# Routing weights by way of DRAM, their product with the attention output on GpSimd, expert products in four banks

## The edit

The transposed weights (16 rows in fp32, one transpose for both sequences) are copied to SBUF, stored to DRAM and loaded back, each partition reading all rows. GpSimd multiplies them with the attention output, one sequence in one instruction. The four groups of spreading products, the selector matrix and VectorE's multiplications are gone. The bank that was `ps_wide` is now `ps_out[1]`, and the two output banks also hold five of a pair's 16 expert products (2, 3, 6, 7 and 14).

```diff
-        weight = sb("weight", [P, 2, E])
-        weight16 = sb("weight16", [P, 2, P], fp16)
-        weightT = sb("weightT", [P, 2, S], fp16)
+        weight = sb("weight", [P, P])
+        weightT = sb("weightT", [2 * E, S])
+        weight_rows = nc.dram_tensor("weight_rows", [2 * E, S], fp32, kind="Internal").ap()
+        wide_weight = sb("wide_weight", [P, 2, E, S])
...
-        ps_out = pb("ps_out", [P, C])
-        ps_wide = pb("ps_wide", [P, HE, S])
+        ps_out = [pb(f"ps_out{t}", [P, C]) for t in range(2)]
...
+        wide_open = [p[:, 0:D3] for p in ps_out]
+        product_banks = (narrow + wide_open) * 2 + narrow + tall + [narrow[1], narrow[0], wide_open[0], narrow[1]]
+
+        had_bank = [13, 15, 14, None] + list(range(6)) + [None, None, 9, 8, None, 12]
...
+                if A_ is not None:
+                    done, stored = kept(A_.done), kept(16 * A_.done)
+                    sp.wait_ge(weightT_copied, done)
+                    sp.dma_start(weight_rows, weightT[:]).then_inc(rows_stored, 16)
+                    sp.wait_ge(rows_stored, stored)
+                    sp.dma_start(wide_weight[:].rearrange("p t e s -> p (t e s)"),
+                                 weight_rows.rearrange("(o r) s -> o (r s)", o=1).broadcast_to([P, 2 * E * S]))\
+                      .then_inc(wide_in, 16)
...
+            def weigh(O, t):
+                if t == 0:
+                    pool.wait_ge(ao_copied, O.done)
+                    pool.wait_ge(wide_in, kept(16 * O.done))
+                after(pool, ao_split[t], O.before)
+                pool.tensor_tensor(out=ao_e[:, t, :, :], in0=wide_weight[:, t, :, :],
+                                   in1=aoT[:, t:t + 1, :].broadcast_to([P, E, S]), op=ALU.mult)\
+                    .then_inc(ao_e_ready[t], 1)
...
+                if O is not None:
+                    weigh(O, 0)
+                    weigh(O, 1)
...
-                after(act, ao_e_ready[3], A_.before)
+                after(act, ao_e_ready[1], A_.before)
                 act.wait_ge(ao_ready, A_.done)
+                act.activation(weightT[:], ps_attn[0:2 * E, 2 * S:3 * S], ACT.Copy).then_inc(weightT_copied, 1)
                 act.activation(aoT[:].rearrange("p t s -> p (t s)"), ps_attn[:, 0:2 * S], ACT.Copy)\
                    .then_inc(ao_copied, 1)
-                act.activation(weightT[:].rearrange("p t s -> p (t s)"), ps_attn[:, 2 * S:4 * S], ACT.Copy)\
-                   .then_inc(weightT_copied, 1)
...
             def weighted_high(O, t):
-                act.wait_ge(ao_e_ready[2 * t + 1], O.done)
+                after(act, out_ready[t], O.before)
+                act.wait_ge(ao_e_ready[t], O.done)
...
-                dve.scalar_tensor_tensor(out=weight[:], in0=wexp[:, A_.slot, :, :], scalar=SA,
-                                         in1=wide(inv_w2[:], E), op0=ALU.mult, op1=ALU.mult)
-                steps.mark(dve.scalar_tensor_tensor(out=weight16[:, :, 0:E], in0=wexp[:, A_.slot, :, :], scalar=SA,
-                                                    in1=wide(inv_w2[:], E), op0=ALU.mult, op1=ALU.mult))
-                steps.wait()
-                dve.tensor_tensor(out=weight16[:, :, E:2 * E], in0=weight[:], in1=weight16[:, :, 0:E],
-                                  op=ALU.subtract).then_inc(weight_ready, 1)
+                dve.scalar_tensor_tensor(out=weight[:, 0:2 * E].rearrange("p (t e) -> p t e", t=2),
+                                         in0=wexp[:, A_.slot, :, :], scalar=SA, in1=wide(inv_w2[:], E),
+                                         op0=ALU.mult, op1=ALU.mult).then_inc(weight_ready, 1)
                 assert steps.count == WEIGHT_STEPS
-
-            def weigh(O, t, h):
-                if t == 0 and h == 0:
-                    dve.wait_ge(ao_copied, O.done)
-                dve.wait_ge(wide_ready[2 * t + h], O.done)
-                dve.tensor_tensor(out=ao_e[:, t, h * HE:(h + 1) * HE, :], in0=ps_wide[:],
-                                  in1=aoT[:, t:t + 1, :].broadcast_to([P, HE, S]), op=ALU.mult)\
-                   .then_inc(ao_e_ready[2 * t + h], 1)
...
-                if i < 2:
+                if i < 3:
                     after(pe, taken[had_bank[i]], Q.before)
+                elif i == 3:
+                    if O is not None:
+                        after(pe, y_ready[1], O.before)
+                elif i == 14:
+                    if O is not None:
+                        pe.wait_ge(y_ready[0], O.done)
+                    else:
+                        pe.wait_ge(taken[6], Q.done)
...
-                for t in range(2):
-                    pe.matmul(ps_attn[:, t * S:(t + 1) * S], qkv[:, A_.slot, t, 2 * D:D3], p2T[:, t, :],
-                              start=True, stop=True)
-                    last = pe.matmul(ps_attn[:, (2 + t) * S:(3 + t) * S], weight16[:, t, :], ident16[:], start=True,
-                                     stop=True)
+                pe.transpose(ps_attn[:, 2 * S:3 * S], weight[:], ident[:])
+                for t in range(2):
+                    last = pe.matmul(ps_attn[:, t * S:(t + 1) * S], qkv[:, A_.slot, t, 2 * D:D3], p2T[:, t, :],
+                                     start=True, stop=True)
                 last.then_inc(ao_ready, 1)
 
-            def widen_weights(O, t, h):
-                if t == 0 and h == 0:
-                    after(pe, y_ready[1], O.before)
-                    if is_first(O):
-                        pe.wait_ge(selectors_ready, 1)
-                    pe.wait_ge(weightT_copied, O.done)
-                else:
-                    pe.wait_ge(ao_e_ready[2 * t + h - 1], O.done)
-                for k in range(HE):
-                    last = pe.matmul(ps_wide[:, k, :], own_row[:, h * HE + k, :], weightT[:, t, :], start=True,
-                                     stop=True)
-                last.then_inc(wide_ready[2 * t + h], 1)
-
-            def out_expert(O, j, bits):
+            def out_expert(O, Q, j, bits):
                 t, e = divmod(j, E)
-                psum = ps_out[:] if t == 0 else ps_wide[:].rearrange("p e s -> p (e s)")
+                psum = ps_out[t][:]
                 if e == 0:
                     if is_first(O):
                         pe.wait_ge(wo_split, E // 2)
-                    if t == 0:
-                        after(pe, y_ready[0], O.before)
+                    if Q is not None:
+                        pe.wait_ge(taken[6 + t], Q.done)
+                    else:
+                        after(pe, y_ready[t], O.before)
...
-                run(widen_weights, O, 0, 0)
                 q(0, 1)
                 run(hidden, F)
                 run(attention_scores, A_)
-                run(widen_weights, O, 0, 1)
                 q(2, 3)
                 run(scores, F)
                 if is_first(F):
                     squares_of_columns()
-                run(widen_weights, O, 1, 0)
                 q(4)
                 run(transpose_p2, A_)
                 q(5)
-                run(widen_weights, O, 1, 1)
```

More of the change, by code:

```diff
@@ L80, in routed_ffn_kernel @@
         ident = sb("ident", [P, P])
-        ident16 = sb("ident16", [P, P], fp16)
         ones = sb("ones", [P, P])
@@ L107, in routed_ffn_kernel @@
         ones16 = sb("ones16", [P, P], fp16)
-        own_row = sb("own_row", [P, E, P], fp16)
         zeros16 = sb("zeros16", [P, D3], fp16)
@@ L186, in routed_ffn_kernel @@
         ps_qkv = [pb(f"ps_qkv{i}", [P, 512]) for i in range(2)]
-        ps_out = pb("ps_out", [P, C])
-        ps_wide = pb("ps_wide", [P, HE, S])
+        ps_out = [pb(f"ps_out{t}", [P, C]) for t in range(2)]
         tall = [p[:].rearrange("p c s -> p (c s)")[:, 0:D3] for p in ps_tall]
         narrow = [p[:, 0:D3] for p in ps_qkv]
-        product_banks = narrow * 5 + tall + narrow * 2
-        had_bank = [14, 15] + list(range(8)) + [None, None, 8, 9, 12, 13]
+        wide_open = [p[:, 0:D3] for p in ps_out]
+        product_banks = (narrow + wide_open) * 2 + narrow + tall + [narrow[1], narrow[0], wide_open[0], narrow[1]]
+        had_bank = [13, 15, 14, None] + list(range(6)) + [None, None, 9, 8, None, 12]
         W1_in = sem("W1_in")
@@ L207, in routed_ffn_kernel @@
         ident_ready = sem("ident_ready")
-        selectors_ready = sem("selectors_ready")
+        weights_zeroed = sem("weights_zeroed")
         consts_ready = sem("consts_ready")
@@ L255, in routed_ffn_kernel @@
         size_ready = sem("size_ready")
-        ROUTE_STEPS, WEIGHT_STEPS = 15, 3
+        ROUTE_STEPS, WEIGHT_STEPS = 15, 2
         routed = sems("routed", ROUTE_STEPS)
@@ L279, in routed_ffn_kernel @@
         weightT_copied = sem("weightT_copied")
-        wide_ready = sems("wide_ready", 4)
-        ao_e_ready = sems("ao_e_ready", 4)
+        rows_stored = sem("rows_stored")
+        wide_in = sem("wide_in")
+        ao_e_ready = sems("ao_e_ready", 2)
         ao_hi_ready = sems("ao_hi_ready", 2)
@@ L330, in _, with kept @@
```

(31 more changed lines are left out.)

## What the kernel has to compute

```python
x = hidden_states.reshape(b * t, c)
logits = xn @ sn - jax.nn.sigmoid(gates)
...
q = jnp.einsum('tc,ecd,te->td', x, q_proj, m)      # k and v alike
...
attn_out = jnp.einsum('bqk,bkd->bqd', attn, vh).reshape(b * t, D)
final = jnp.einsum('td,edc,te->tc', attn_out, o_proj, m * routing_weights)
```

## Where the time went without the edit

| what | value |
| --- | --- |
| median time | 1270.88 us |
| profiled execution | 1274.02 us, its span 1272.2 us |
| mean granted TensorE clock | 0.982 |
| TensorE (PE) busy | 1189.9 us, 94% |
| VectorE (DVE) busy | 757.8 us, 60% |
| ScalarE (ACT) busy | 385.8 us, 30% |
| GpSimd (POOL) busy | 112.1 us, 9% |
| DMA | 59.52 MB, mean 47 GB/s |
| chain that ended last | PE 87%, DVE 8%, issue 3%, ACT 1%, POOL 1% |

### Its profile

The page is one execution under the profiler, slowest core; times in us unless marked ns, Lnnn a source line. Parts: engine busy times, 40 slices in busy tenths (PEclk is TensorE's granted clock), DMA queues, the critical chain, the costliest instruction groups (busy, mean ns, idle before and its releaser), DMA issues.

```text
span 1272.2 us, 23965 instructions
## 1 busy us (share of the span) xinstructions
PE 1189.9 (94%) x8443; PEld 765.8 (60%) x8443; DVE 757.8 (60%) x2031; ACT 385.8 (30%) x943; POOL 112.1 (9%) x231
## 2 busy tenths in 40 slices
PE   4888998989999999889999999999999999999987
PEld 3566565656666656556666666666666666656543
DVE  5557646665655665665765655655556566566443
ACT  4333223233323223332332323322233222332111
POOL 2110011110001110110111110001100111000000
PEclk9989999999999989999999999999999999999997
DMA  7510111011111101111111101111011100110000
GB/s 192 166 35 2 51 43 43 26 52 49 41 49 49 43 15 49 49 43 48 49 49 49 49 8 49 41 49 49 8 49 41 49 28 29 49 41 33 33 33 35
DMA packets 42114, 59.52 MB, mean 47 GB/s; under 512 B 3680, under 2 KB 16480, under 8 KB 42080
## 3 DMA queue, kind: packets, MB, share of 16 engines
q1 hardware_dynamic: 42080, 59.05, 14.2%
HBM read 42.26 MB, written 16.78 MB: 46 GB/s over the span
## 4 chain that ended last, share of the span: by engine, by line
PE 87%; DVE 8%; issue 3%; ACT 1%; POOL 1%; DMA 0%; DVEq 0%; POOLq 0%; ACTq 0%
PE ps_qkv L1048 15%; PE ps_qkv L1049 15%; PE ps_qkv L1050 15%; PE ps_out L1115 9%; PE ps_wide L1115 7%; PE ps_tall L1000 5%; PE ps_front L981 3%; PE ps_tall L970 2%; DVE qkv L675 2%; PE ps_wide L1095 2%; PE ps_attn L1080 1%; PE ps_attn L1059 1%; PE ps_tall L1048 1%; PE ps_tall L1049 1%; PE ps_tall L1050 1%
## 5 line engine op out<-in xcount | busy, mean ns | idle before, releaser
L675 DVE SCALAR_TENSOR_TENSOR qkv<-ps_qkv,mask_share,qkv 128x384 f32<-128x384 f32 x384 | 236.6, 616 | 294.9 <-PE ps_qkv L1051 282.8
L1048 PE MATMUL ps_qkv<-w_hi,pool_hl 128*128 128x384 f16 x1184 | 389.9, 329 | 16.0 <-DVE qkv L675 9.9
L1049 PE MATMUL ps_qkv<-w_lo,pool_hl 128*128 128x384 f16 x1184 | 390.0, 329 | 0.0
L1050 PE MATMUL ps_qkv<-w_hi,pool_hl 128*128 128x384 f16 x1184 | 389.5, 329 | 0.0
L1048 PEld LDWEIGHTS ps_qkv<-w_hi,pool_hl 128*128 128x128 f16 x1184 | 116.8, 99 | 97.4 <-issue 27.3
L1050 PEld LDWEIGHTS ps_qkv<-w_hi,pool_hl 128*128 128x128 f16 x1184 | 116.8, 99 | 78.9 <-issue 3.4
L1049 PEld LDWEIGHTS ps_qkv<-w_lo,pool_hl 128*128 128x128 f16 x1184 | 116.5, 98 | 65.7 <-issue 2.2
L526 ACT ACTIVATE rexp<-gated 128x16 f32<-128x16 f32 x32 | 6.9, 216 | 357.2 <-DVE gated L840 357.2
L410 POOL TENSOR_TENSOR sq_half<-pool_sq 128x256 f32<-128x256 f32 x64 | 46.5, 726 | 727.1 <-ACT pool_sq L518 727.1
L522 ACT ACTIVATE ao_hi<-ao_e 128x1024 f16<-128x1024 f32 x64 | 67.2, 1050 | 104.5 <-DVE ao_e L742 104.5
L742 DVE TENSOR_TENSOR ao_e<-ps_wide,aoT 128x512 f32<-128x512 f32 x128 | 87.3, 682 | 4.5 <-PE ps_wide L1095 4.5
(11 more groups left out here) (182 smaller groups left out, 1843.6 us busy)
## 6 DMA issues: line engine op xcount, KB each, us to landing
x_sb<-in_x_dram SPq DMA_DIRECT2D x32, 512.0 KB, 3.7
xo_sb<-in_x_dram SPq DMA_DIRECT2D x32, 512.0 KB, 4.3
out_dram<-xo_sb SPq DMA_DIRECT2D x64, 256.0 KB, 2.0
w_raw<-in_L_ffn_q_proj_dram SPq DMA_DIRECT2D x8, 256.0 KB, 4.4
w_raw<-in_L_ffn_k_proj_dram SPq DMA_DIRECT2D x8, 256.0 KB, 4.6
w_raw<-in_L_ffn_v_proj_dram SPq DMA_DIRECT2D x8, 256.0 KB, 5.3
wo_raw<-in_L_ffn_o_proj_dram SPq DMA_DIRECT2D x8, 256.0 KB, 5.7
W_raw<-in_L_cond_W_dram SPq DMA_DIRECT2D x1, 256.0 KB, 3.7
```

What stands on the lines that cost most here:

```text
L675: dve.scalar_tensor_tensor(out=qkv[:, Q.slot, t, :], in0=product_banks[i], scalar=mask_share[:, Q.slot, t, e:e + 1], in1=qkv[:, Q.slot, t, :],
L1048: pe.matmul(psum, hi[:, c, :], w_hi[:, e, c, :], start=(c == 0), stop=False)
L1049: pe.matmul(psum, hi[:, c, :], w_lo[:, e, c, :], start=False, stop=False)
L1050: pe.matmul(psum, lo[:, c, :], w_hi[:, e, c, :], start=False, stop=(c == NC - 1))
```

## Forecast, written ahead of the run

The prediction took TensorE, busy 94% of the span, to bound the kernel. It summed 28 us (spreading products), 13 (handshake) and 12 (bank waits) to 53 us, from 1270.9 to 1218 us, with a range of 1190 to 1248 us.

## Measured

The kernel now needs 3.8% less time.

The changed kernel takes 1221.55 us (median of four runs, 1219.79 to 1222.46) against 1269.59 us for the kernel before on the same chip: a ratio of 0.9619, 95% interval 0.9599 to 0.9639, or 48 us less. The profiled execution has a span of 1217.9 us.

The account below looks back on a forecast made before the run.

Parts of the forecast that it names:

- the sum of 53 us: Whole kernel: 28 us from spreading products, 13 from the handshake and 12 from bank waits, taken off 1270.9 us.
- The products: TensorE's 512 products that spread the routing weights: removing 128 groups of four, 0.22 us each, gains about 28 us.
- The handshake over the one wide bank: TensorE waited 13.0 us for VectorE's product at the single wide bank; all 13 us were counted as gained.
- The expert products in four banks in place of two: TensorE's waits of 9.9 and 7.7 us for VectorE to empty a bank: 12 of these 17.6 us gained.
- other chains take part back: Chains between TensorE, ScalarE and VectorE take back some gain, as fewer products are left to cover them; no size given.
- VectorE's 87.3 us of multiplications: VectorE loses 87.3 us of multiplications; named beside the bank waits, with no separate term in the sum.
- The added work off the path: GpSimd's products, 2.9 us each (186 us over 64), and a DMA round trip of 8 to 10 us should stay off the path.
- The way to a slower kernel: Late round trip and GpSimd products hold ScalarE, then TensorE: 3 us in 32 pairs, 96 us, 1314 us; slower, chance 0.08.
- The small transposes: On TensorE, two half-precision products a pair go and one full-precision transpose comes, so they nearly cancel.

## Afterwards

### Why the time fell, and which steps of the prediction held

The kernel fell from 1269.6 to 1221.6 us, 48 us, where 1218 us with a range of 1190 to 1248 us was forecast. The time and the bound (TensorE, busy 94% before and after) were right, but that the sum of 53 us came out near the measured 48 is luck: two of its terms were some 12 us too large each, and one of 13 to 15 us was missing.

The main cause is that the routing weights no longer pass through TensorE and VectorE. Two halves of it cost about the same. With the 512 spreading products put back on TensorE (two banks for the experts, nobody waiting for them) the kernel took 1249.2 us in place of 1233.7, about 16 us. With the multiplication put back on VectorE as well it took 1263.2 us, 14 us more; with that alone put back into the changed kernel, 1236.2 in place of 1221.6 us, 13 to 15 us. The banks are third: with the expert products back in two banks the changed kernel took 1233.7 us, 10 to 12 us more.

- **The products, forecast 28 us, measured 16.** This step failed in its size. It took the 0.22 us that four of them take in the chain of waits, for all 128 groups. Each group did take 0.22 to 0.24 us when put back, but the kernel grew by little more than half of the sum. Part of it is shown: where TensorE would stand for something else, a group fills the stop, and the waits for banks fell by 4.6 us when the products came back (TensorE's idle time by 7.7 us). The busy time grew by 19.0 us in the profiled execution, not by 28, at a mean granted clock of 0.986 against 0.982, which is worth an estimate of at most 5 us; the rest of the gap stays open.
- **The handshake over the one wide bank, forecast 13 us, measured 1 to 2 us, within the measurement.** This step failed. TensorE did wait 13.0 us for VectorE's product, in the kernel before and in the one with the handshake put back. But the same kernel without it (1263.2 against 1264.4 us) waited 9.0 us more for banks. By these waits VectorE was late either way, and TensorE met that at the next thing that it needed from it.
- **The expert products in four banks in place of two, forecast to gain 12 of 17.6 us of waits, measured 10 to 12.** This held, though no working stood behind the 12. The forecast that other chains take part back held too: 30.6 us of waits vanished, and waits for the router's mask (7.1 to 16.8 us) and for the exponentials (6.1 and 4.9 us, not listed before) took 20.7 us of them.
- **VectorE's 87.3 us of multiplications, forecast to count only through the banks, measured 13 to 15 us with two banks or four.** This is the term that was missing from the sum. Part of it is order, not load: VectorE made the second product late in the slot, ScalarE stood 2.95 us before the high parts, and behind them in its program order was the copy that TensorE's pooling needs. With that copy moved ahead of them, VectorE still multiplying, TensorE's wait for it went from 7.2 to 0.5 us and the kernel from 1236.2 to 1228.4 us (4 us only by the ratios to the kernel before, with overlapping intervals). GpSimd takes 2.37 us for what VectorE does in two times 0.68 us, and the kernel is faster all the same: it begins as soon as the slot before has its mask, and in the slot looked at both products were made by 624.0 us, 4.7 us before ScalarE came to the first high parts. The other 7 to 9 us stay open. The granted clock bears on them: it was 0.972 to 0.976 with VectorE multiplying, 0.972 to 0.978 with the copy moved as well, and 0.979 to 0.980 in the changed kernel, and with VectorE multiplying TensorE was busy 6.8 us longer over the same products. VectorE's multiplications at an earlier place in its order were not tried.
- **The added work off the path.** This held, but for a few microseconds. GpSimd was estimated at 2.9 us a product and took 2.37 us; the round trip was estimated at 8 to 10 us and took some 6.1 us, and the rows lay ready 9.5 us before GpSimd read them. The way to a slower kernel, a late round trip that holds ScalarE, did not come: ScalarE waited for GpSimd once, 8.3 us, for the last pair. Once, near 1145 us, GpSimd's products held back VectorE's steps towards the mask (two of them took 4.3 us more than usual, shown below), and TensorE stood 1.0 us for the mask.
- **The small transposes, forecast to cancel nearly.** With products, multiplication, handshake and two banks back, and only the DMA, the small transposes and VectorE's small steps left of the change, the kernel took 1264.4 us against 1270.5, ratio 0.9949 (0.9927 to 0.9972). So some 6 us of gain (3 to 9 by the interval) lie in these, or in what the products of constants that stood in for the spreading ones cost less than the real ones. The trace makes part of it likely: from the start of the attention output with the weights' transposes to the next product TensorE took 0.69 us before (600.44 to 601.13) and 0.59 us after (602.54 to 603.13), which is an estimate of 3 us over 32 pairs. It was not measured alone. The forecast of nearly nothing was too low by about that.

Two pages of the Trainium skill bear on GpSimd's part. "GPSIMD Engine Reference", section "Elementwise — side-by-side cycle accounting", gives about 2.6 cycles of 1.2 GHz an element for a two-input operation; an estimate from it is 2.2 us for 1024 elements, and the trace shows 2.37 us, 7% more, which agrees roughly. "SBUF — State Buffer", section "Who interferes with whom", says that a VectorE instruction with two inputs in SBUF contends with a GpSimd instruction that reads SBUF. The trace agrees where the two meet, in the first slot with output weights (VectorE's and GpSimd's timelines of the changed kernel):

```profile
100.57 3.09 DVE L678 SCALAR_TENSOR_TENSOR wo_lo<-wo_raw,wo_hi 128x1024 f16<-128x1024 f32 x1
104.67 2.28 DVE L678 SCALAR_TENSOR_TENSOR wo_lo<-wo_raw,wo_hi 128x1024 f16<-128x1024 f32 x1
100.24 5.63 POOL L419 TENSOR_TENSOR ao_e<-wide_weight,aoT 128x1024 f32<-128x1024 f32 x2
```

The same VectorE instruction took 1.22 us in the kernel before, and in the changed kernel with the multiplication back on VectorE; with two banks and GpSimd multiplying the two took 2.93 and 2.28 us. Of GpSimd's 64 multiplications the median is 2354 ns, the shortest 2340, and the longest, 3330, is the second of this pair. Near 1145 us two small instructions on the way to the mask ran beside GpSimd's products and took over 2 us each, against medians of 0.16 and 0.17 us (the second has only one input tensor):

```profile
1145.01 2.31 DVE L803 TENSOR_TENSOR norm<-size,share 128x2 f32<-128x2 f32 x1
1147.35 2.28 DVE L807 TENSOR_SCALAR norm_max<-norm 128x2 f32<-128x2 f32 x1
```

VectorE's subtraction for the low parts (`ao_lo`, two inputs in SBUF) took 1216 ns on average before and after, but it is no test: in the changed kernel none of the 64 runs while GpSimd multiplies. In the slot around 620 us GpSimd starts when VectorE has just made the mask, and none of VectorE's instructions in the 4.67 us of the two products has both inputs in SBUF.

### What to carry to other kernels

Waits by line are not terms to add up: ask for each what the engine would wait for next if this one were gone; here 13.0 us of waits gave 1 to 2 us, and where 30.6 us of waits went, 20.7 us came up elsewhere. The same goes for work on the bounding engine, which can cost less than its duration, as where it fills a stop (0.22 us a group, 16 us for 128 groups). When two variants differ by a few microseconds, compare the granted clock too: the changed kernel with VectorE multiplying took 1233.48 us at a mean of 0.976 and 1238.47 us at 0.972. A slower engine that can start a step early may beat a faster one that makes it late, when a third engine stands for it in program order.

### What the runs showed of the hardware

Reading 16 rows back from DRAM into all 128 partitions (1 MB in SBUF) landed in 4.7 us, while a load of 512 KB from DRAM landed in 3.5 us, and the load behind the store of the 16 rows was issued 1.4 us after the store; the whole DMA traffic went from 47 to 77 GB/s without a longer load of `x` (3.7 us before, 3.5 after). A VectorE instruction with both inputs in SBUF took 3.09 us beside GpSimd's multiplication and 1.22 us without it, and GpSimd's took 3.33 in place of 2.35 us.
